# Loads by tile and half, PSUM second operands, magnitudes transposed with the activations, and rounded FFN weights transposed by DMA

## The chip, the cores and the metric

One program runs on all 8 cores of one Trainium2 chip. Each core takes 512 of the 4,096 tokens and no core talks to another. The metric is the time of one execution in device microseconds, that of the slowest core. The engines are PE (TensorE), DVE (VectorE), ACT (ScalarE), POOL (GpSimd) and SP (SyncE, which here only issues DMAs and waits).

## The reference, cut to what matters

```
# x [4,1024,256], ctx [4,77,256]; 16 heads of 16; HID = 1024
def attn(query, kv):
    Q, K, V = (a @ W.T + b for ...)
    weights = softmax(Q K^T / sqrt(16))
    return (weights V) @ Wo.T + bo
def block_quant(v):                       # blocks of 32 along the last axis
    e = floor(log2(max(max|block|, 2**-126)))
    scale = exp2(e - 3)
    return round(v / scale) * scale
def ffn(x):
    h = block_quant(x) @ block_quant(w_fc).T + b_fc
    h = gelu(h)                           # the exact one
    return block_quant(h) @ block_quant(w_proj).T + b_proj
x = x + attn(layernorm(x), ctx)
return x + ffn(layernorm(x))
```

## The kernel before, in words

The 512 tokens of a core are four tiles t of 128 (NT = 4); the attention takes them as two halves u of 256. Every engine has its own program, written out by hand in its order; the engines meet in semaphores, so an instruction whose semaphore is late holds up all that stands behind it on its engine.

Stages. **Front**: layer norm 1 of a tile is statistics on DVE (`ln1_stats`, `ln1_moments`, `ln1_add_eps`), a power of -0.5 on POOL (`root1`) and a scaling on DVE (`ln1`); PE transposes it (`x_transpose`), ACT copies it out of PSUM (`x_copy`), PE projects keys and queries (`keys`, `q_project`). **Attention**: 8 tiles of scores per half go through PE only for their row maxima (`max_scores`), which DVE takes (`maxima`, L984); the maxima are transposed (`max_transpose`, L448) and subtracted inside the score matmuls (`scores`), ACT takes the exponentials, DVE makes the low parts (`p_low`, L977), PE forms the values (`pv`). **Output projection and layer norm 2** (`wo_project`, `residual1`, `ln2_*`), whose root is again on POOL (`root2`, `root_power`). **FFN**: `ffn1`, `gelu`, the block maxima of the hidden half (`hid_block_max`, L946), their exponents (`hid_scale`, `hid_magnitudes`), rounding (`round_hid`, L226, shared by POOL and DVE), transposes on PE, `ffn2`, `residual2` (L1102) and the store.

Rounding is done by adding a magnitude m (a power of two made from the block's maximum) and subtracting it again, so that the addition drops the low bits. For the hidden activations the subtraction is left out: hq holds value plus magnitude, and ffn2 takes the magnitudes' part off again with one more matmul of the magnitudes (`mag_spread`, `added_transpose`, `added_copy`) against `neg_wsum`, the summed second weights (`weight_sums`, L577).

The FFN weights are rounded in the kernel: DVE makes maxima and magnitudes by half (`weight_block_max`, `weight_scale` L1058, `weight_magnitudes` L950), POOL adds and subtracts them by quarter (`round_weights`, L324 and L327), eight quarters in all, and PE transposes each half of each matrix (`weight_transpose`, L534, 8 blocks at a time into one PSUM bank), which ACT copies out (`weight_copy`). All loads stand at the head of the queues of SP and ACT; only the three small bias rows (`b_rows`, which wait for `bias_parts` on POOL) and `w_proj` come later.

Of the kernel before, what the change touches and what calls it, by code (L numbers as in the profile page):

```python
# [25 lines left out]
ALU = mybir.AluOpType  # L26
# [8 lines left out]
P = 128  # L35
# [19 lines left out]
MC = HID // P  # L55
WARM = 16
# [10 lines left out]
POOL_BLOCKS = [24, 24, 24, 16]  # L67
POW_F32 = 2.0 ** (23 - 1 - M_BITS + 1)
POW_BF16 = 2.0 ** (7 - M_BITS)
assert 0 < REST <= SLOT and GH * SLOT == P and HB * SUB == P  # L70

CTX_COLS = KEYS
ID32, RMASK = 0, P
C32 = P + GH + 2
ID16, HMASK = 0, P
FOLD_AT = P - P // MC
NEG_ID = P + GH
C16 = NEG_ID + P
# [3 lines left out]
def xattn_ffn(nc, x, ctx, wk, wq, wv, wo, bias, row_bias, w_fc, w_proj, const32, const16, fold16, select, out):  # L82
    es = ExitStack()
    with es:
# [12 lines left out]
        ident_bf, head_mask, neg_ident = c16[:, 0:P], c16[:, HMASK:HMASK + GH], c16[:, NEG_ID:]  # L97
# [3 lines left out]
        wkT, wqT, wvT, woT = (sb(n, [P, KC, D]) for n in ("wkT", "wqT", "wvT", "woT"))  # L101
# [52 lines left out]
        x_mag = sb("x_mag", [P, NT, NB])  # L154
# [3 lines left out]
        h_mag = sb("h_mag", [P, NT, HB])  # L158
# [26 lines left out]
        s_wt, s_wc = (sem(n) for n in ("weights_transposed", "weights_copied"))  # L185
# [3 lines left out]
        s_mv1, s_rs1, s_mv2, s_rs2 = (sem(n) for n in ("ln1_moments_ready", "ln1_root_ready", "ln2_moments_ready", "ln2_root_ready"))  # L189
# [12 lines left out]
        s_hT, s_hTc, s_9T, s_9Tc = (sem(n) for n in ("hq_transposed", "hqT_copied", "added_transposed", "added_copied"))  # L202
# [18 lines left out]

        def rounded_hid(engine, t, blocks):
# [3 lines left out]
            return engine.tensor_tensor(hq[:, t, cols].rearrange("p (b k) -> p b k", k=BLK), hid[:, t, cols].rearrange("p (b k) -> p b k", k=BLK),  # L226
# [14 lines left out]
        def _(sp):  # L241
            for name, dst, src in (("x0", x_in[:, 0:2, :], x[:, 0:2, :]), ("wk", wkT[:, :, :], wk), ("x1", x_in[:, 2:4, :], x[:, 2:4, :]),
# [3 lines left out]
                if name == "sel":  # L246
                    sp.wait_ge(s_pad, 1)
# [14 lines left out]
        def _(pool):  # L262
# [15 lines left out]
            def root1(u):  # L278
                root(mv1, rstd1, 2 * u, 2, s_mv1, u + 1, s_rs1)
# [1018 lines left out]
```

## Time and profile before

| what | us |
|---|---|
| time before, median of 3 runs | 68.86 (68.76 to 70.39) |
| time of the profiled execution | 68.74 |
| its span on the slowest core (core 3) | 67.2 |
| spans of the 8 cores | 64.5 to 67.2 |
| busy on core 3: PE, DVE, POOL, ACT | 55.2, 51.2, 38.8, 36.0 |

The span is the time from the first to the last instruction of a core; the execution's time is 1.54 us more. From the page of core 3, the 40 slices of its span (1.68 us each), a digit being the busy share in tenths:

```profile
PE   0899019997999979989999999999898759894930
DVE  2810646968997999998999667688989999999230
ACT  0070206129046874353335969589977839965800
POOL 4200051979708999996859986978740718671000
PEclk9999999559999999999999999999999999999999
```

Two engines are near full through the middle. The second half of the row of DVE is full from slice 29 to 36, the FFN. PEclk shows that TensorE's granted clock of core 3 was at its lower level in two slices of the front; on the other seven cores it was at the upper one throughout.

### The profile page before, as it was taken

The page shows a single profiled execution, that of the slowest core. Times are in us where ns is not written, and L with a number is a line of the kernel's source. Part 1 is how long each engine was busy: PE and PEld are TensorE (multiplying, and loading weights), DVE is VectorE, ACT ScalarE, POOL GpSimd, SP SyncE. Part 2 cuts the span into 40 slices and gives each one's busy share as a digit, 9 for nine tenths or more (in the row PEclk, how much of TensorE's full clock was granted, in tenths as well). Part 3 has the DMA queues.
Part 4 walks back from the last instruction along what each step waited for, and adds up shares of the span by engine and source line. Part 5 has one row for each costly group of instructions (what it writes and reads, how often), then busy time and mean ns, then how long its engine had stood idle before and what let it go on. Part 6 is the DMA issues. An engine that isn't in the chain of part 4 may idle for free.

```text
span 67.2 us, 1665 instructions; the slowest of 8 cores (64.5 to 67.2 us)
## 1 busy us (share of the span) xinstructions
PE 55.2 (82%) x463; PEld 39.8 (59%) x463; DVE 51.2 (76%) x126; ACT 36.0 (54%) x76; POOL 38.8 (58%) x58
## 2 busy tenths in 40 slices
PE   0899019997999979989999999999898759894930
PEld 0333019764777748669999798966362235774820
DVE  2810646968997999998999667688989999999230
ACT  0070206129046874353335969589977839965800
POOL 4200051979708999996859986978740718671000
PEclk9999999559999999999999999999999999999999
DMA  0296999860039400000000000000000000002222
GB/s 0 66 148 177 333 280 182 324 244 2 4 80 395 166 0 5 0 0 5 10 0 0 0 0 0 0 10 0 0 5 0 0 0 0 0 10 78 78 78 78
DMA packets 2744, 4.63 MB, mean 69 GB/s; under 512 B 658, under 2 KB 1568, under 8 KB 2608
## 3 DMA queue, kind: packets, MB, share of 16 engines
q1 hardware_dynamic: 2132, 4.31, 21.1%
q10 hardware_dynamic: 604, 0.23, 1.7%
q8 instruction: 4, 0.07, 0.4%
q14 instruction: 4, 0.03, 0.1%
HBM read 4.00 MB, written 0.52 MB: 67 GB/s over the span
## 4 chain that ended last, share of the span: by engine, by line
PE 58%; DVE 13%; issue 9%; DMA 9%; ACT 4%; POOL 1%; DVEq 0%; ACTq 0%; POOLq 0%
DMA x_in<-x 9%; PE ps L414 8%; PE ps L521 5%; PE ps L491 5%; PE ps L442 4%; PE ps L534 3%; PE ps L466 3%; PE ps L614 3%; DVE h_mag L946 2%; PE ps L468 2%; PE ps L469 2%; PE ps L467 2%; DVE xq L1043 2%; DVE hq L226 2%; PE ps L567 2%
## 5 line engine op out<-in xcount | busy, mean ns | idle before, releaser
L268 POOL TENSOR_TENSOR rstd<-mv,neg_half 128x1 f32<-128x1 f32 (+1 forms) x6 | 3.6, 604 | 9.6 <-DVE mv L967 8.4
L792 ACT ACTIVATE prob<-ps 128x512 f32<-128x512 f32 x10 | 6.0, 598 | 5.8 <-PE ps L469 5.6
L226 POOL TENSOR_TENSOR hq<-hid,h_mag 128x768 bf16<-128x768 f32 (+1 forms) x4 | 5.5, 1372 | 5.7 <-DVE h_mag L950 5.7
L984 DVE TENSOR_REDUCE neg_max<-ps 128x4 bf16<-128x308 f32 x16 | 6.9, 470 | 1.2 <-PE ps L442 1.2
L977 DVE TENSOR_TENSOR p_lo<-prob 128x512 bf16<-128x512 f32 x6 | 7.2, 1193 | 0.0
L388 PE MATMUL ps<-idle 128*128 128x512 bf16 x16 | 5.0, 478 | 1.9 <-DVE idle L1115 1.9
L324 POOL TENSOR_TENSOR wf_nat<-wf_nat,w_mag 128x512 f32<-128x512 f32 x4 | 4.6, 1158 | 2.2 <-DVE w_mag L950 2.2
L414 PE MATMUL ps<-xnT,wqT 128*128 128x256 f32 x16 | 5.8, 516 | 0.0
L466 PE MATMUL ps<-q_hi,kb_hi 128*128 128x256 bf16 x20 | 5.4, 272 | 0.0
L835 ACT ACTIVATE hqT<-ps 128x512 bf16<-128x512 bf16 x8 | 4.7, 601 | 1.4 <-PE ps L602 1.4
L469 PE MATMUL ps<-maxT,sel 128*128 128x256 bf16 x20 | 5.5, 273 | 0.0
L468 PE MATMUL ps<-q_hi,kb_lo 128*128 128x256 bf16 x20 | 5.5, 272 | 0.0
L467 PE MATMUL ps<-q_lo,kb_hi 128*128 128x256 bf16 x20 | 5.4, 272 | 0.0
L946 DVE TENSOR_REDUCE h_mag<-hid 128x16 f32<-128x512 f32 x8 | 5.2, 675 | 0.0
L324 POOL TENSOR_TENSOR wp_nat<-wp_nat,w_mag 128x512 f32<-128x512 f32 x4 | 4.6, 1157 | 1.0 <-DVE w_mag L950 1.0
L813 ACT ACTIVATE hid<-ps 128x512 f32<-128x512 f32 x8 | 4.7, 601 | 0.9 <-PE ps L567 0.9
L327 POOL TENSOR_TENSOR wf_q<-wf_nat,w_mag 128x512 bf16<-128x512 f32 x4 | 4.5, 1114 | 0.9 <-POOL wf_nat L324 0.5
L442 PE MATMUL ps<-kb_hi,q_hi 128*128 128x256 bf16 (+1 forms) x32 | 4.1, 233 | 0.9 <-DVE neg_max L984 0.5
L327 POOL TENSOR_TENSOR wp_q<-wp_nat,w_mag 128x512 bf16<-128x512 f32 x4 | 4.5, 1114 | 0.6
L567 PE MATMUL ps<-wfT,xqT 128*128 128x512 bf16 x16 | 4.8, 378 | 0.0
L614 PE MATMUL ps<-wpT,hqT 128*128 128x256 bf16 x32 | 4.6, 272 | 0.0
L780 ACT ACTIVATE q_hi<-ps,b_in 128x256 bf16<-128x256 f32 x4 | 1.9, 476 | 5.1 <-PE ps L414 5.1
(136 smaller groups left out, 160.9 us busy)
## 6 DMA issues: line engine op xcount, KB each, us to landing
wf_nat<-w_fc SPq DMA_DIRECT2D x2, 512.0 KB, 10.0
wp_nat<-w_proj SPq DMA_DIRECT2D x1, 1024.0 KB, 5.3
x_in<-x SPq DMA_DIRECT2D x2, 256.0 KB, 6.4
out<-y SPq DMA_DIRECT2D x4, 128.0 KB, 1.8
wkT<-wk SPq DMA_DIRECT2D x1, 256.0 KB, 6.5
wqT<-wq SPq DMA_DIRECT2D x1, 256.0 KB, 7.3
wvT<-wv SPq DMA_DIRECT2D x1, 256.0 KB, 7.8
woT<-wo SPq DMA_DIRECT2D x1, 256.0 KB, 10.1
```

What stands on the lines that cost most here:

```text
L226: return engine.tensor_tensor(hq[:, t, cols].rearrange("p (b k) -> p b k", k=BLK), hid[:, t, cols].rearrange("p (b k) -> p b k", k=BLK), h ...
L324: g.tensor_tensor(w, w, m, ALU.add).then_inc(s_wadd, 1)
L327: g.tensor_tensor(dst, w, m, ALU.subtract).then_inc(s_wq, 1)
L414: i = mm(ps[:, Q0 + n, 0:HALF], wqT[:, k, n * P:(n + 1) * P], xnT[:, k, half(u)], start=(k == 0), stop=(k == KC - 1))
L442: last = mm(dst[:, :, keys], q_hi[:, c // 2, tok(2 * u + i)], k[:, 4 * (c % 2):4 * (c % 2) + 4, :], start=True, stop=True)
L466: mm(dst, kb_hi[:, g, cols], q_hi[:, g, half(u)], start=True, stop=False)
L467: mm(dst, kb_hi[:, g, cols], q_lo[:, g, half(u)], start=False, stop=False)
L468: mm(dst, kb_lo[:, g, cols], q_hi[:, g, half(u)], start=False, stop=False)
L469: i = mm(dst, sel[:, at:at + P], maxT[:, half(u)], start=False, stop=True)
L614: i = mm(dst, hqT[:, t, m, :], wpT[:, m, :], start=False, stop=(m == MC - 1))
L977: v.tensor_tensor(p_lo[:, u, units, :], prob[:, u, units, :], p_hi[:, u, units, :], ALU.subtract).then_inc(s_plo, 1)
L984: v.tensor_reduce(neg_max[:, 2 * u + i, 4 * c:4 * c + 4], ps[:, max_bank(u, s), 0:4 * KEYS].rearrange("p (h k) -> p h k", h=4), AX.X, ALU. ...
```

## The change

What it does, in the order of the program:

- **Loads.** x comes as tile 0, tile 1 and tiles 2 and 3; wk and wq by halves of their outputs, interleaved. The float32 constants are no longer loaded: ACT widens them from the bfloat16 ones and makes the negated identity (`widen_constants`). On SP the bias rows move ahead of `w_fc`, `select`, `wo` and `fold`, which were at the head.
- **Front.** Layer norm 1 goes by tile 0, tile 1, tiles 2 and 3. The masked key blocks of group 0 move from DVE to POOL, `bias_parts` ahead of them. Tiles 2 and 3 are transposed after four of the score tiles. `rest_values` loses two small copies to POOL.
- **Weights.** `weight_transpose` (PE) and `weight_copy` (ACT) are gone. SP issues four DMA transposes from SBUF to SBUF, one as soon as two quarters are rounded; `ffn1` and `weight_sums` wait for them.
- **Magnitudes.** Each small chain maximum, scale, exponent goes through separate tensors with a spare column and rows of three, in place of one tensor in place. For tiles 2 and 3 the magnitudes of x are written to PSUM, and so is the second half of the hidden activations of tiles 2 and 3 (`hid_half`), so that `add_x`, `round_x` and `round_hid` there have one SBUF operand and one in PSUM.
- **Layer norm 2.** `ln2_add_eps` moves from DVE to POOL, ahead of the root.
- **FFN tail.** The magnitudes stand ahead of the hidden activations in `hq` and are transposed and copied with the first half (5 blocks, then 4); `added_transpose` and `added_copy` are gone. POOL rounds 16 of 32 blocks of tile 2 (24 before); the magnitudes of tile 3 are made in one piece; `residual2(0)` moves behind all rounding.

```diff
-POOL_BLOCKS = [24, 24, 24, 16]
+LN1_TILES = [[0], [1], [2, 3]]
+POOL_BLOCKS = [24, 24, 16, 16]
+IN_PSUM = [2, 3]
...
+            for name, dst, src in (("x0", x_in[:, 0, :], x[:, 0, :]), ("x1", x_in[:, 1, :], x[:, 1, :]),
+                                   ("wk0", wkT[:, 0], wk[:, 0]), ("wq0", wqT[:, 0], wq[:, 0]), ("wk1", wkT[:, 1], wk[:, 1]), ("wq1", wqT[:, 1], wq[:, 1]),
+                                   ("x23", x_in[:, 2:4, :], x[:, 2:4, :]), ("wv", wvT[:, :, :], wv)):
                 sp.dma_start(dst, src).then_inc(ld[name], 16)
 
             sp.wait_ge(s_bpart, 4)
             sp.wait_ge(s_pad, 2)
             for n in range(3):
                 sp.dma_start(b_rows[n:n + 1, :].rearrange("o (m n) -> o m n", m=BIAS_ROWS), b_part[n][:, :]).then_inc(ld_rows, 16)
+            for name, dst, src in (("wf0", wf_nat[:, 0:HID], w_fc[:, 0:HID]), ("sel", sel[0:H, :], select), ("wf1", wf_nat[:, HID:], w_fc[:, HID:]),
+                                   ("wo", woT[:, :, :], wo), ("fold", fold[:, :], fold16)):
+                sp.dma_start(dst, src).then_inc(ld[name], 16)
             sp.dma_start(wp_nat[:, :], w_proj).then_inc(ld["wp"], 16)
+            for f in range(2):
+                sp.wait_ge(s_wq, 2 * f + 2)
+                sp.dma_start_transpose(wfT[:, 4 * f:4 * f + 4, :, :].rearrange("p m k n -> p (m k) n"),
+                                       wf_q[:, 4 * f:4 * f + 4, :].rearrange("p m d -> p (m d)")).then_inc(s_wft[f], 16)
+            for f in range(2):
+                sp.wait_ge(s_wq, 2 * f + 6)
+                sp.dma_start_transpose(wpT[:, f, :, :], wp_q[:, f, :]).then_inc(s_wpt[f], 16)
...
+        def hid_half(t, f):
+            return ps[:, F1_0 + 2 * (t % 2) + 1, :] if f and t in IN_PSUM else hid[:, t, f * 512:(f + 1) * 512]
...
             def weight_sums():
-                pe.wait_ge(s_wc, 4)
+                for half_done in s_wpt:
+                    pe.wait_ge(half_done, 16)
...
             def ln2_magnitudes(t):
                 dve.wait_ge(s_dve, done["xs", t])
-                exponent(x_mag[:, t, :]).then_inc(s_xmag, 1)
+                if t in DVE_X:
+                    dve.wait_ge(s_attn, NT)
+                exponent(own_mag(t) if t in DVE_X else x_mag[:, t, :], x_thin[:, t]).then_inc(s_xmag, 1)
+            def own_mag(t):
+                return ps[:, HT0 + t % 2, 0:NB + 1]
...
+            def hid_scale(t):
+                dve.wait_ge(s_dve, done["h", t, 1])
+                done["hs", t] = step(scaled(h_thin[:, t], h_max[:, t, :], TINY, POW_BF16, ALU.max, ALU.mult))
```

The order of the queues, at three places. On SP the program before has these rows from the fourth load on (names are those of the tiles, the numbers the shape):

```order
L248 DMA wqT<-wq 128x512
L248 DMA sel<-select 16x1280
L248 DMA wvT<-wv 128x512
L248 DMA wf_nat<-w_fc 128x1024 x2
L248 DMA woT<-wo 128x512
L248 DMA fold<-fold 128x240
L253 DMA b_rows<-b_part 1x14x128 x3
L254 DMA wp_nat<-w_proj 128x2048
L257 DMA out<-y 128x256 x4
```

and the changed one these:

```order
L267 DMA wvT<-wv 128x512
L272 DMA b_rows<-b_part 1x14x128 x3
L275 DMA wf_nat<-w_fc 128x1024
L275 DMA sel<-select 16x1280
L275 DMA wf_nat<-w_fc 128x1024
L275 DMA woT<-wo 128x512
L275 DMA fold<-fold 128x240
L276 DMA wp_nat<-w_proj 128x2048
L279 DMA_TRANSPOSE wfT<-wf_q 128x8x128 x2
L283 DMA_TRANSPOSE wpT<-wp_q 128x8x128 x2
L286 DMA out<-y 128x256 x4
```

All of `w_fc` now stands behind the bias rows, and four transposes stand ahead of the stores. On DVE, the front of the program before, from the last statistics of tiles 2 and 3 on (mv is the mean and variance, neg_max the row maxima, w_mag the weights' magnitudes):

```order
L967 TENSOR_SCALAR mv<-mv 128x2
L1098 TENSOR_TENSOR kb_hi<-k_hi,c 128x512
L1098 TENSOR_TENSOR kb_hi<-k_hi,c 128x8x13
L1090 SCALAR_TENSOR_TENSOR k_lo<-ps,b_in,k_hi 128x77 x2
L943 TENSOR_SCALAR xn<-x_in,mv,rstd 128x256 x2
L984 TENSOR_REDUCE neg_max<-ps 128x4 x2
L946 TENSOR_REDUCE w_mag<-wf_nat 128x32
L984 TENSOR_REDUCE neg_max<-ps 128x4
L1058 TENSOR_SCALAR w_mag<-w_mag 128x32
L984 TENSOR_REDUCE neg_max<-ps 128x4 x5
```

and of the changed one:

```order
L948 TENSOR_SCALAR xn<-x_in,mv,rstd 128x256 x2
L1099 SCALAR_TENSOR_TENSOR k_lo<-ps,b_in,k_hi 128x77
L971 BN_STATS stats<-x_in 128x6 x2
L976 BN_AGGR mv<-stats 128x2 x2
L981 TENSOR_SCALAR mv<-mv 128x2
L1099 SCALAR_TENSOR_TENSOR k_lo<-ps,b_in,k_hi 128x77
L998 TENSOR_REDUCE neg_max<-ps 128x4 x2
L948 TENSOR_SCALAR xn<-x_in,mv,rstd 128x256 x2
L998 TENSOR_REDUCE neg_max<-ps 128x4 x2
L951 TENSOR_REDUCE w_max<-wf_nat 128x32
L998 TENSOR_REDUCE neg_max<-ps 128x4
L960 TENSOR_SCALAR w_thin<-w_max 128x3x11
```

The key blocks are gone from DVE, and the first weight maxima (which wait for the first half of `w_fc`) stand behind four tiles of maxima and ahead of the other four. On DVE again, the end of the program before:

```order
L946 TENSOR_REDUCE h_mag<-hid 128x16 x2
L1076 TENSOR_SCALAR h_mag<-h_mag 128x16 x2
L950 TENSOR_SCALAR h_mag<-h_mag 128x16 x2
L1102 TENSOR_TENSOR y<-ps,x 128x256
L226 TENSOR_TENSOR hq<-hid,h_mag 128x256
L226 TENSOR_TENSOR hq<-hid,h_mag 128x512
L1102 TENSOR_TENSOR y<-ps,x 128x256 x3
```

and of the changed one:

```order
L951 TENSOR_REDUCE h_max<-hid 128x16
L951 TENSOR_REDUCE h_max<-ps 128x16
L960 TENSOR_SCALAR h_thin<-h_max 128x3x11
L964 TENSOR_SCALAR h_mag<-h_thin 128x33
L247 TENSOR_TENSOR hq<-ps,h_mag 128x512 x2
L1104 TENSOR_TENSOR y<-ps,x 128x256 x4
```

Two small instructions and one residual are gone from between the last maxima and the last rounding, and both roundings read PSUM.

## Rows read from the trace of the kernel before

**Rows 1.** Span and mean granted clock of two of the cores.

```profile
core 1: 66.9 us, clock 1.000
core 3: 67.2 us, clock 0.975
```

**Rows 2.** Timeline of DVE, core 1: start, length, line, what, idle before.

```profile
6.90 0.75 DVE L957 BATCH_NORM_STATS2 stats<-x_in 128x6 f32<-128x256 f32 x2 [3.29 <-DMA x_in<-x]
...
9.24 0.73 DVE L943 TENSOR_SCALAR xn<-x_in,mv,rstd 128x256 f32<-128x256 f32 x2 [0.96 <-POOL rstd L268]
...
11.56 1.72 DVE L1098 TENSOR_TENSOR kb_hi<-k_hi,c 128x512 bf16<-128x512 bf16 x2 [0.29 <-ACT k_hi L776]
...
15.13 1.20 DVE L946 TENSOR_REDUCE w_mag<-wf_nat 128x32 f32<-128x1024 f32 x1
...
16.64 1.06 DVE L1058 TENSOR_SCALAR w_mag<-w_mag 128x32 f32<-128x32 f32 x1
17.62 2.00 DVE L984 TENSOR_REDUCE neg_max<-ps 128x4 bf16<-128x308 f32 x5
```

**Rows 3.** Timeline of POOL, core 1: key blocks, first and last of four bias parts.

```profile
12.07 1.42 POOL L293 TENSOR_TENSOR kb_hi<-k_hi,c 128x512 bf16<-128x512 bf16 x2
13.44 0.28 POOL L305 CAST b_part<-b_f 14x128 bf16<-14x128 f32 x1
...
14.84 0.41 POOL L311 TENSOR_TENSOR b_part<-b_rest,b_part 14x128 bf16<-14x128 f32 x1
```

**Rows 4.** Timeline of SP's queue, core 1: DMA issues, start and length.

```profile
15.38 2.50 SPq L253 DMA_DIRECT2D b_rows<-b_part  x3
17.93 0.56 SPq L254 DMA_DIRECT2D wp_nat<-w_proj  x1
```

**Rows 5.** DMA issues, core 1: count, KB each, median us to landing.

```profile
wp_nat<-w_proj SPq DMA_DIRECT2D x1, 1024.0 KB, 5.5
...
out<-y SPq DMA_DIRECT2D x4, 128.0 KB, 1.9
```

**Rows 6.** Chain of waits that ended last, core 3: start, length, piece.

```profile
28.86 0.27 PE ps L448 x2
...
39.32 0.45 PE ps L534 x8
...
49.06 1.03 PE ps L577 x8
...
64.61 0.42 DVE y L1102
```

**Rows 7.** Timeline of DVE, core 3, attention to end.

```profile
23.23 0.89 DVE L1113 COPY v_rest<-c 128x8 f32<-128x8 f32 x1
...
47.86 0.64 DVE L950 TENSOR_SCALAR x_mag<-x_mag 128x8 int32<-128x8 int32 x1
...
49.04 0.48 DVE L1038 SCALAR_TENSOR_TENSOR xn<-xc,rstd,x_mag 128x256 f32<-128x256 f32 x1 [0.49 <-DVE x_mag L950]
...
52.88 1.40 DVE L1043 TENSOR_TENSOR xq<-xn,x_mag 128x256 bf16<-128x256 f32 x1
...
58.79 0.62 DVE L1076 TENSOR_SCALAR h_mag<-h_mag 128x16 f32<-128x16 f32 x2
...
59.44 0.28 DVE L950 TENSOR_SCALAR h_mag<-h_mag 128x16 int32<-128x16 int32 x2
...
59.65 0.42 DVE L1102 TENSOR_TENSOR y<-ps,x 128x256 f32<-128x256 f32 x1
...
59.99 1.70 DVE L226 TENSOR_TENSOR hq<-hid,h_mag 128x256 bf16<-128x256 f32 x2
```

**Rows 8.** Timeline of POOL, core 3: last weight quarter, x of tile 1.

```profile
42.76 1.05 POOL L327 TENSOR_TENSOR wp_q<-wp_nat,w_mag 128x512 bf16<-128x512 f32 x1
...
47.86 0.61 POOL L336 TENSOR_TENSOR xq<-xn,x_mag 128x256 bf16<-128x256 f32 x1
```

**Rows 9.** Groups by form, core 3: busy us, mean ns of one, idle before.

```profile
L1002 DVE TENSOR_TENSOR x<-ps,x_in 128x256 f32<-128x256 f32 x4 | 1.7, 425 | 0.8 <-PE ps L521 0.7
```

More of the change, by code:

```diff
@@ L55 @@
 MC = HID // P
+H_CHUNKS = [range(0, 1 + MC // 2), range(1 + MC // 2, 1 + MC)]
+WB = MC * D // BLK // 2
 WARM = 16
@@ L225, in rounded_hid @@
             shape = [P, blocks.stop - blocks.start, BLK]
[L226 removed]
+            src = hid_half(t, 1) if blocks.start == HB // 2 else hid[:, t, cols]
+            return engine.tensor_tensor(hq[:, t, P:][:, cols].rearrange("p (b k) -> p b k", k=BLK), src.rearrange("p (b k) -> p b k", k=BLK),
                                         h_mag[:, t, blocks].unsqueeze(2).to_broadcast(shape), ALU.add)
@@ L313, in value_ones @@
             def value_ones():
-                pool.wait_ge(ld["c32"], 16)
+                pool.wait_ge(s_const, 1)
                 g.tensor_copy(v_main[:, :, 2 * DH:], parity.unsqueeze(1).to_broadcast([P, PAIRS, 2])).then_inc(s_zero, 1)
+                for n in range(G):
+                    g.tensor_copy(v_rest[:, n, :, 2 * DH:], row_mask.rearrange("p (j i) -> p j i", i=2)).then_inc(s_zero, 1)
             quarters = [0]
@@ L649, in _ @@
             q_minus_high(0, 0)
+            q_minus_high(0, 1)
+            max_scores(0, 2)
+            max_scores(0, 3)
             x_transpose(2)
             x_transpose(3)
-            q_minus_high(0, 1)
-            for s in range(2, 5):
-                max_scores(0, s)
+            max_scores(0, 4)
             q_project(1, 0)
@@ L1125, in _ @@
             ln1_add_eps(1)
-            k_high_blocks()
+            ln1(0)
+            ln1(1)
             k_low(0)
+            ln1_stats(2)
+            ln1_moments(2)
+            ln1_add_eps(2)
             k_low(1)
-            ln1(1)
             maxima(0, 0)
             maxima(0, 1)
+            ln1(2)
+            maxima(0, 2)
+            maxima(0, 3)
             weight_block_max(0, 0)
-            maxima(0, 2)
+            maxima(0, 4)
             weight_scale(0, 0)
-            for s in range(3, 8):
+            for s in range(5, 8):
                 maxima(0, s)
@@ L1277, in chunks, with halves @@
         return laid(w.reshape(KC, P, -1).transpose(1, 0, 2))
+    def halves(w):
+        return laid(w.reshape(KC, P, G, P).transpose(1, 2, 0, 3))
     x, ctx = np.asarray(x).reshape(CORES, P, NT, D), np.asarray(ctx_1024)
```

342 lines of the change are left out of this document (154 added, 188 removed).

## The prediction, made before the changed kernel ran

> **What bounds the kernel now.** I read the spans of the cores first. They differ by their front alone: core 1 has a late first load, core 3 the same and a spell at the lower clock (mean 0.975), and they end at 66.9 and 67.2 us [rows 1]. So the front is worked out on core 1, where the clock doesn't blur it, and everything behind it on core 3, whose times the page has.
>
> Then the timelines and the chain of waits, stage by stage. In the front DVE starts when x lands (6.90), scales the first pair at 9.24, spends 1.72 us on key blocks from 11.56 (while POOL does the other group's, so one blocks the other), and reaches the first weight maxima at 15.13; the last five tiles of maxima end at 17.62 + 2.00 = 19.62 [rows 2, 3]. To the second transpose of maxima at 28.86 on core 3 DVE is the one that is full. From there PE carries the chain through scores, values, projections and weight transposes up to the FFN [rows 6]. From 49.04 DVE is full again, up to the two last roundings, which end at 59.99 + 1.70 = 61.69 [rows 7]; transposes, copies and matmuls end with the last residual at 64.61 + 0.42 = 65.03 [rows 6]. The reader should see in rows 7 how many DVE instructions last far longer than their kind: 0.89 for a copy of 8 columns, 0.64 for 8 integers, 1.40 for a rounding of 256 columns. Each overlaps a POOL instruction. The residual add of 256 columns with one operand in PSUM never does that: four of them at a mean of 425 ns [rows 9].
>
> **Front: 0 gained.** Tile 1 lands, by the same bytes, about when the pair did (6.90); it can't be far earlier. One tile in place of two saves one statistics and one scaling instruction, half of 0.75 and of 0.73 [rows 2]: some 0.6 us with the gaps, so POOL is free at 8.5 or so. There the bias parts now stand first, 13.44 to 15.25 = 1.8 us [rows 3]: 10.4. The key blocks of group 0 follow, 1.42 [rows 3]: 11.9. Score tiles can so start at 12.5 (behind the second projection), two rounds of maxima, a scaling of 0.8 and two more rounds (0.40 each, from 2.00 for five [rows 2]) bring DVE to the weight maxima at 15.3, about as before (15.13), but with four tiles of maxima left where six were. That would end at 15.3 + 1.20 + 4 x 0.40 + 0.2 = 18.3, 1.3 us earlier than 19.62, also because the 1.06 us scaling that POOL blocked at 16.64 [rows 2] is now of a form made to avoid that.
>
> But its data are late. SP issues w_fc's first half behind the three bias rows: they are ready at 10.4, and take 2.50 us to issue [rows 4], so 12.9. 512 KB lands, between 1.9 us for 128 KB and 5.5 us for 1,024 KB, after some 3.5 [rows 5]: 16.4. DVE waits 1.1 us at 15.3, with four tiles of maxima queued behind, which the transpose of maxima on PE waits for, and POOL's first quarter waits for the magnitudes. What the front wins it loses there: 19.4 against 19.62. I take 0. Ends: 1.3 gained if the half lands by 15.3 (1.9 us, the small transfer's time, would do it [rows 5]); 1.3 lost if the split loads, with twice the packets, land tile 1 one to one and a half us later. The spell at the lower clock gives core 3 0.3 us over core 1 [rows 1]; with PE's idle time ahead of the first transpose shorter I don't expect it, but count nothing for it.
>
> **Attention: 0.7 gained.** The small copies leave DVE, among them the 0.89 us one at 23.23 [rows 7]; they lie inside the stretch in which DVE is full, ahead of 28.86 [rows 6]. I take 0.7 of it, as maxima also wait for PE there. Ends 0 and 1.3 (both copies and one blocked magnitude step).
>
> **Weight transposes on DMA.** PE loses four groups of eight, about 0.45 us each in the chain [rows 6], 1.8 in all, and ACT its four copies. That is not 1.8 off the end: x of tile 0 is rounded by POOL, behind the last weight quarter, which ends at 42.76 + 1.05 = 43.81 [rows 8], and POOL takes over four small additions from DVE. So most of PE's 1.8 us turns into waiting for POOL, and I count it only in the next part. In return the last transpose has to land before `weight_sums`, at 49.06 [rows 6], with ffn1 of tile 1 behind it on PE, which ACT and then DVE wait for. From 43.81 that is 5.2 us of cover. The first three have six us each to themselves: four halves from 19.62 [rows 2] to 43.81. No row shows a DMA transpose. Nearest below is the lone store of 128 KB, 1.9 us, and for 256 KB by the same line some 2.4 [rows 5]; above, the 1,024 KB load, 5.5 us. The queue is empty there, so I take under 5.2 us and a cost of 0.
>
> The Trainium skill (DMA: Bandwidth & Descriptors, section Latency and other measured facts) puts the effective rate of a DMA transpose at 261 to some 400 GB/s, an estimate of 1 us of transfer for 256 KB beside the fixed part. By it the cost would be 0 as well, with 2 us more of cover; no row here can say.
>
> The same page of the Trainium skill speaks against it in the table of instruction times at the end of the section Why a DMA increments its semaphore by 16 and not by 1: on generations up to this one a transpose from SBUF to SBUF costs its issuer 32 cycles per tile (262,144 for 8,192), since each tile is pushed alone. By that the issue itself could take microseconds; this is the second rival below.
>
> **FFN on DVE: 2.8 gained.** Terms, all on DVE's own stretch:
> - Entry. `add_x(2)` at 49.04 comes after a 0.64 us step that was blocked (two of its kind last 0.28 together at 59.44 [rows 7]) and 0.49 idle: some 0.95. PE's 1.8 us and the earlier ACT let it start sooner, but x of tile 1 leaves POOL at 47.86 + 0.61 = 48.47 [rows 8] as before, and feeds the next gelu. I take 0.75.
> - The blocked rounding, 1.40 with both operands in SBUF, becomes 0.42 with one in PSUM [rows 7, 9]: 0.98.
> - Tile 3's four small steps, from 58.79 to 59.72, become two, half the time: 0.93 - 0.45 = 0.48 [rows 7].
> - `residual2(0)` moves behind the roundings: 59.99 - 59.65 = 0.34 [rows 7].
> - The last two roundings, 1.70 for 256 + 512 columns [rows 7], become two of 512 columns in PSUM. At 0.42 for 256 [rows 9] and about one column a ns, 0.67 each: 1.34, 0.36 gained.
>
> Sum 2.9. The end, 65.03 - 61.69 = 3.34, stays: ACT loses four small copies and gets longer ones (640 columns). ACT becomes the next to be late, since three copies stand at the end; I take off 0.1. Ends: 1.4 if ACT or POOL's rounding takes over halfway, 3.6 if the whole 0.95 and some of ACT's work come through.
>
> **Sum.** 68.74 (profiled; the median is 68.86) - 0 - 0.7 - 2.8 = 65.2 us.
>
> **Rivals.**
> 1. Front opens (0.15): w_fc lands in time, 1.3 us more: 63.9. For it: the bus is free by then, so a half may land as fast as the small store; against: bias parts and 2.50 us of issues move along.
> 2. A DMA transpose takes long, the rival that ends slower (0.1). Up to 5.2 us are covered. If only its latency is long, each us above is lost, and the 3.5 are eaten at 8.7 us. If they also run one after the other, they pile up from 6 us or so each: at 8 us each, from 25.6 (the first half, 6 us behind 19.62), the last lands at 57.6, 8.5 behind 49.06: 73.7. Against: an empty queue, 256 KB.
> 3. Front loses (0.15): split loads land tile 1 later, by 1.3: 66.5.
> 4. The FFN only wins its blocked instruction and the end (0.15), 1.4 in place of 2.8, as POOL carries `root2` with its four additions, or ACT is late: 66.6.
> 5. Nothing to measure (0.08), within 2%: two of the losses together, 68.
>
> **How the numbers follow.** My case has 0.37: 64.4 to 66.0. Measurement tells 2% from no change: faster means below 67.5. Cases 1, 3, 4 and mine lie below it, 0.82; some of 2 and 5 within, 0.1; slower 0.08. The range leaves out the long transposes and the very best: 63.3 to 67.5.
>
> **What would show it.** Front: DVE idle ahead of the first weight maxima, waiting for w_fc, 1 us. Attention: no DVE copy for v_rest, second transpose of maxima 0.7 us closer to the first. Transposes: time from issue to landing under 5.2 us, PE not idle ahead of `weight_sums`. FFN: roundings from PSUM at 0.42 and 0.67 us beside a busy POOL, DVE's stretch ending 3 us sooner after the last weight quarter. It is wrong if PE waits for a transpose, if tile 1 lands after 8 us, or if ACT is full in the last 6 us.

## The result, and the profile after

| | before | after |
|---|---|---|
| time, median (lowest to highest) | 69.62 us (68.76 to 70.41) | 70.86 us (69.81 to 72.3) |
| ratio, 95% interval | 1 | 1.0153 (1.0107 to 1.0199) |
| profiled execution: time, span | 68.74, 67.2 us | 69.92, 68.3 us |

65.2 us was predicted, with a range of 63.3 to 67.5. The changed kernel is 1.5% slower, clear of the noise but inside 2%. (Some executions have one die at a lower clock; medians here run over all executions of a kernel, ratios leave those out, and where they left too few there is no ratio.)

Spans and granted clocks of five cores after:

```profile
core 0: 67.0 us, clock 0.975
...
core 3: 62.5 us, clock 1.000
...
core 5: 66.9 us, clock 1.000
core 6: 68.3 us, clock 0.970
core 7: 65.0 us, clock 1.000
```

They spread over 5.8 us. Core 3 has 62.5 us, where it had 67.2 before [rows 1]; but before it had a late first load and a spell at the lower clock, so not all of that is the change. What the slow cores lose lies in the front of the program. On core 6, the slowest: SP's queue, then DVE, then PE (start, length, line, what, idle before and who ended it):

```profile
10.25 2.54 SPq L272 DMA_DIRECT2D b_rows<-b_part  x3
12.84 0.53 SPq L275 DMA_DIRECT2D wf_nat<-w_fc  x1
```

```profile
14.32 0.85 DVE L998 TENSOR_REDUCE neg_max<-ps 128x4 bf16<-128x308 f32 x2
19.60 1.22 DVE L951 TENSOR_REDUCE w_max<-wf_nat 128x32 f32<-128x1024 f32 x1 [4.42 <-DMA wf_nat<-w_fc]
```

```profile
22.60 0.27 PE L492 MATMUL ps<-c,neg_max 128*128 128x128 bf16 x2 [3.64 <-DVE neg_max L998]
```

w_fc's first half is issued at 12.84 and lands 6.66 us later (chain of waits of core 6: start, length):

```profile
12.84 6.66 DMA wf_nat<-w_fc
```

DVE stands still for 4.42 us with four tiles of maxima behind it, and PE for 3.64. Then the clock falls. The stretches of core 6 (busy us and count of PE, PEld, DVE, ACT, POOL; then the granted clock, the busy share of the DMA engines, GB/s):

```profile
16.00:20.00 4.00, 2.96 (x24) 2.10 (x23) 0.40 (x1) 0.95 (x2) 1.34 (x3) 1.00 0.93 203
20.00:24.00 4.00, 1.40 (x7) 1.08 (x8) 3.86 (x9) 0.86 (x4) 1.16 (x2) 0.91 0.97 327
24.00:28.00 4.00, 4.00 (x29) 3.02 (x28) 2.33 (x8) 2.25 (x5) 3.64 (x4) 0.66 0.12 43
```

0.66 means 1.2 GHz for two thirds of that stretch and 2.4 for the rest. While the half is on its way (the first line) the DMA engines are 0.93 busy, yet they move only 203 GB/s, and seven other cores read the same kind of data. That these reads are what slows it is likely, but no run isolates it. From issue to landing the first half took 4.0 us (core 3) to 6.8 (core 1), and the second up to 8.0 (core 2). The DMA issues of core 6 (KB each, median us to landing):

```profile
wf_nat<-w_fc SPq DMA_DIRECT2D x2, 512.0 KB, 6.9
wp_nat<-w_proj SPq DMA_DIRECT2D x1, 1024.0 KB, 10.3
...
wfT<-wf_q SPq DMA_TRANSPOSE x2, 3.9
wpT<-wp_q SPq DMA_TRANSPOSE x2, 3.1
```

w_proj took 5.5 us in the kernel before [rows 5]; here it is 10.3, behind w_fc, wo and fold. In the kernel before the same view has w_fc itself too, issued there among the first loads, with the same row on core 1 and in the page of core 3:

```profile
wf_nat<-w_fc SPq DMA_DIRECT2D x2, 512.0 KB, 10.0
```

The Trainium skill (HBM Reference, section Specifications (TRN2)) says that the two cores of a pair share the bandwidth of one memory domain, about 358 GB/s each; the 327 GB/s of the middle stretch are near that, the 203 are not explained by it.

Three stretches of every core tell where the time went: the start of the first maxima of w_fc; from there to the end of tile 1's rounded x (POOL's last step for x); from there to the end of the last residual. For core 3 before, the second stretch ends with the last of [rows 8], 47.86 + 0.61 = 48.47.

| | first w_fc maxima | to x of tile 1 | to the last residual |
|---|---|---|---|
| before, all cores | 13.0 to 16.1 | 32.3 to 33.1 | 16.0 to 16.6 |
| after, all cores | 15.1 to 19.6 | 30.2 to 31.4 | 15.05 to 15.07 |
| before, core 3 | 16.11 | 32.36 | 16.56 |
| after, core 6 | 19.60 | 31.40 | 15.07 |

The last two rows give the result: +3.49 - 0.96 - 1.49 = +1.04 us, beside 1.1 us between the two spans. Cores 3, 4, 5 and 7 take 30.2 us in the middle and cores 0, 1, 2 and 6 31.3 to 31.4. Core 2 waits 1.9 us more for w_fc's second half; on the other three the clock falls.

DVE on core 3 after, from the rounding of x beside POOL to the end:

```profile
49.19 0.41 DVE L1058 TENSOR_TENSOR xq<-xn,ps 128x256 bf16<-128x256 f32 x1
...
54.63 1.29 DVE L247 TENSOR_TENSOR hq<-ps,h_mag 128x512 bf16<-128x512 f32 x2
...
59.90 0.42 DVE L1104 TENSOR_TENSOR y<-ps,x 128x256 f32<-128x256 f32 x1 [0.67 <-PE ps L638]
```

The first two answer to 1.40 and 1.70 us in [rows 7]: both are as short as forecast (0.42 and 1.34). But from the last rounding (55.92) to the end (60.32) it is 4.40 us, and was 3.34. ACT shows that end, with PE's waits beside it:

```profile
55.80 0.70 ACT L847 ACTIVATE hqT<-ps 128x640 bf16<-128x640 bf16 x1 [0.76 <-PE ps L621]
56.40 0.30 ACT L842 ACTIVATE hq<-h_mag 128x128 bf16<-128x128 f32 x1
56.60 0.59 ACT L847 ACTIVATE hqT<-ps 128x512 bf16<-128x512 bf16 x1
57.49 0.70 ACT L847 ACTIVATE hqT<-ps 128x640 bf16<-128x640 bf16 x1 [0.30 <-PE ps L621]
58.36 0.60 ACT L847 ACTIVATE hqT<-ps 128x512 bf16<-128x512 bf16 x1 [0.17 <-PE ps L621]
```

```profile
56.95 0.44 PE L621 MATMUL ps<-c,hq 128*128 128x128 bf16 x5 [0.59 <-ACT hq L842]
```

Four copies start between 55.80 and 58.36, and among them stands tile 3's spread, for which PE waits 0.59 us though its magnitudes were ready at 54.7.

### The profile page after: what moved, and what is told of

The parts are those of the page before. It is cut to its first block, busy times and chain, and to the rows that moved or that the text cites. A ratio compares the mean times of both kernels' runs of the same rounds, so it can differ in the third digit from the quotient of the medians.

```text
span 68.3 us, 1598 instructions; the slowest of 8 cores (62.5 to 68.3 us)
## 1 busy us (share of the span) xinstructions
PE 53.5 (78%) x431; PEld 38.3 (56%) x431; DVE 44.5 (65%) x121; ACT 32.9 (48%) x70; POOL 41.4 (61%) x67
## 4 chain that ended last, share of the span: by engine, by line
PE 37%; DMA 17%; POOL 14%; issue 12%; DVE 7%; SPq 4%; ACT 3%; POOLq 1%; DVEq 0%; ACTq 0%
DMA wf_nat<-w_fc 10%; DMA x_in<-x 7%; PE ps L638 4%; SPq L272 4%; PE ps L510 3%; PE ps L512 3%; PE ps L511 3%; PE ps L513 3%; DVE neg_max L998 3%; PE ps L621 3%; PE ps L535 2%; POOL hq L247 2%; PE ps L486 2%; PE ps L661 2%; POOL rstd L303 2%
## 5 line engine op out<-in xcount | busy, mean ns | idle before, releaser
L430 PE MATMUL ps<-idle 128*128 128x512 bf16 x16 | 5.7, 537 | 1.9 <-DVE idle L1116 1.9
L847 ACT ACTIVATE hqT<-ps 128x640 bf16<-128x640 bf16 (+1 forms) x8 | 5.2, 648 | 1.3 <-PE ps L621 1.2
L991 DVE TENSOR_TENSOR p_lo<-prob 128x512 bf16<-128x512 f32 x6 | 5.6, 941 | 0.0
L951 DVE TENSOR_REDUCE w_max<-wf_nat 128x32 f32<-128x1024 f32 x2 | 2.4, 1216 | 4.4 <-DMA wf_nat<-w_fc 4.4
L317 POOL TENSOR_TENSOR rstd<-mv,neg_half 128x1 f32<-128x1 f32 (+1 forms) x3 | 1.9, 624 | 5.3 <-DVE mv L981 5.3
L364 POOL TENSOR_TENSOR wp_nat<-wp_nat,w_mag 128x512 f32<-128x512 f32 x4 | 5.1, 1271 | 0.0
L458 PE MATMUL ps<-xnT,wqT 128*128 128x256 f32 x16 | 4.4, 396 | 0.6 <-ACT xnT L781 0.5
L430 PEld LDWEIGHTS ps<-idle 128*128 128x128 bf16 x16 | 2.0, 129 | 5.1 <-issue 4.6
L829 ACT ACTIVATE hid<-ps 128x512 f32<-128x512 f32 x6 | 3.6, 598 | 2.2 <-PE ps L594 2.1
L951 DVE TENSOR_REDUCE h_max<-hid 128x16 f32<-128x512 f32 x6 | 4.1, 677 | 0.5 <-ACT hid L829 0.5
## 6 DMA issues: line engine op xcount, KB each, us to landing
wp_nat<-w_proj SPq DMA_DIRECT2D x1, 1024.0 KB, 10.3
```

The source lines that it names most:

```text
L364: g.tensor_tensor(w, w, m, ALU.add).then_inc(s_wadd, 1)
L430: mm(ps[:, PV0, :], idle[:, 0:P], idle[:, :], start=True, stop=True)
L951: return v.tensor_reduce(dst, src.rearrange("p (b k) -> p b k", k=BLK), AX.X, ALU.max, apply_absolute_value=True)
```

## The experiments

### w_fc ahead of the wait for the bias parts

```
-                                   ("x23", ...), ("wv", ...)):
+                                   ("x23", ...), ("wv", ...), ("wf0", ...), ("wf1", ...)):
                 sp.dma_start(dst, src).then_inc(ld[name], 16)
             sp.wait_ge(s_bpart, 4)
...
-            for name, dst, src in (("wf0", ...), ("sel", ...), ("wf1", ...), ("wo", ...), ("fold", ...)):
+            for name, dst, src in (("sel", ...), ("wo", ...), ("fold", ...)):
```

> The changed kernel with one edit: both halves of w_fc are issued right behind wv, ahead of SP's wait for the bias parts; sel, wo and fold stay behind the bias rows. Theory A (the lateness of w_fc is the loss): the DVE idle time ahead of the first weight maxima (4.4 us on core 6, 1.1 us on core 3) is gone, these maxima start at 15.2 us or earlier on every core, no core falls to the lower clock near 22 to 25 us, and from the maxima to the last residual it takes what core 3 of the changed kernel took, 60.32 - 15.06 = 45.3 us. With 2.2 us behind the last residual and 1.6 outside the span: 64.3 us, 0.93 of the kernel before. Theory B (the front only waits for something else next, for x or the second projection, since the same bytes now come in the same window): weight maxima at 17 us or later, 66 to 67 us. Theory C (the loss is in the FFN, w_fc's wait is covered): 69 us or more.

66.91 us median, lowest 65.75; ratio to the kernel before 0.946 (0.934 to 0.959). No core waits for w_fc any more. The middle takes 30.9 us on all eight cores, the last stretch 15.05. So theory A holds, with 1.5 to 2.6 us less gained than it said. The maxima start at 14.2 to 18.2 us, not by 15.2: on core 5 tile 1 of x, issued with tile 0, landed at 7.7 us. PE waited 2.35 us for that tile's scaling, and then its clock fell (granted 0.85, 0.50 and 0.79 in the three stretches of 2 us from 10 to 16):

```profile
9.16 0.41 PE L448 MATMUL ps<-c,xn 128*128 128x128 f32 x2 [2.35 <-DVE xn L949]
...
11.12 1.77 PE L459 MATMUL ps<-xnT,wqT 128*128 128x256 f32 x4
```

(1.10 us is the same group of four at full clock, on core 0.) On core 1 tile 1 came at the same time, 7.7 us, the clock stayed up, and the maxima start at 16.2: the fall costs core 5 the other 2.0 us. Theory B's mechanism is there for a part of it, with another load than w_fc; theory C is out.

### w_fc behind the wait, but ahead of the bias rows

```
             sp.wait_ge(s_pad, 2)
+            for name, dst, src in (("wf0", ...), ("wf1", ...)):
+                sp.dma_start(dst, src).then_inc(ld[name], 16)
             for n in range(3):
                 sp.dma_start(b_rows[n:n + 1, :]...
```

> The changed kernel with one edit: both halves of w_fc are issued behind SP's wait for the bias parts, but ahead of the three issues of bias rows. It takes away the 2.5 us of issues and keeps the wait. Theory A: w_fc is issued 2.5 us earlier on each core (8.3 to 10.3 us in place of 10.9 to 12.8), and lands at least as much earlier; of core 6's 4.4 us of idle DVE 1.9 are left or fewer, and the spell at the lower clock goes with it: 66.0 us, between the changed kernel and the one with w_fc quite in front. Theory B (the memory is shared by eight cores, and w_fc lands when the bandwidth is there, whatever its issue): issue to landing grows by as much as the issue moves, 69.5 us.

68.75 us median, lowest 66.76, no ratio. w_fc is now issued at 8.7 to 11.7 us, and the wait for its first half is gone on seven cores and 0.7 us on core 4. The slowest core of the profile (68.1 us, clock 0.950) is slow for another reason: its tile 1 of x landed at 8.0 us. The times lie between the two theories, but the landing decides: theory B wanted it to take longer by as much as the issue moved, and it took less, 4.3 to 4.9 us on seven cores and 6.1 on core 4 (median of the two halves), where the changed kernel had 5.1 to 7.1. So taking away the three issues of [rows 4] is nearly enough, with SP's wait for POOL kept.

### The same lateness, put into the kernel before

```
-                                   ("wf0", ...), ("wf1", ...),
                                    ("wo", ...), ("fold", ...)):
...
+            for f in range(2):
+                sp.dma_start(wf_nat[:, f * HID:(f + 1) * HID], w_fc[:, f * HID:(f + 1) * HID]).then_inc(ld[f"wf{f}"], 16)
...
             root1(0)
+            bias_parts()
             value_ones()
             root1(1)
             k_high_blocks()
-            bias_parts()
```

> The kernel before with one part of the change alone: w_fc's halves are issued behind the bias rows, and POOL makes the bias parts right behind the first root, as in the change. Theory A: POOL's root ends at 6.7 to 9.2 us, the parts 1.8 us later, the rows' issues 2.5 us behind that, so that w_fc is issued at 11 to 13.5 us and lands 4 to 7 us later, at 16 to 20 us. DVE comes to the first maxima of w_fc at 13.0 to 16.1 us and waits for it there with the maxima of six tiles behind: 3 us slower on the late cores, 72.5 us, and some cores with the lower clock behind it. Theory B (landing follows the bandwidth, not the issue; in the kernel before fewer things wait): 70.5 us or less.

The edit has two parts: w_fc goes behind the bias rows, and POOL makes the bias parts between its two roots. 77.37 us, all four runs between 76.74 and 77.75; ratio 1.114 (1.102 to 1.127). 7.4 us, more than twice what theory A gave. On core 7:

```profile
11.70 0.78 POOL L306 CAST b_part<-b_f 14x128 bf16<-14x128 f32 x1 [2.48 <-DMA b_f<-row_bias]
```

```profile
14.15 2.51 SPq L252 DMA_DIRECT2D b_rows<-b_part  x3
16.70 1.02 SPq L254 DMA_DIRECT2D wf_nat<-w_fc  x2
```

```profile
22.42 1.22 DVE L947 TENSOR_REDUCE w_mag<-wf_nat 128x32 f32<-128x1024 f32 x1 [4.27 <-DMA wf_nat<-w_fc]
...
29.98 0.86 DVE L985 TENSOR_REDUCE neg_max<-ps 128x4 bf16<-128x308 f32 x2 [2.44 <-PE ps L443]
```

POOL first waits for the bias itself, which moves w_fc's issue to 16.70. It also moves the root of tiles 2 and 3, which stands behind the bias parts, to 14.13, and DVE's scaling of them to 14.92. Every core runs at half clock for a while (mean clocks 0.887 to 0.932), and not all of it comes from w_fc: on cores 2 and 6 the clock is already at 0.84 and 0.91 in the stretch from 12 to 14 us, where PE waits 2.2 us for that scaling, and DVE begins to wait for w_fc only at 15.7 and 15.8. So these two parts cost the kernel before 11% when they come alone, but the 7.4 us are not the price of a late w_fc by itself.

### Maxima of the scores ahead of those of the weights

w_fc stays as late as in the changed kernel.

```
-            weight_block_max(0, 0)
-            maxima(0, 4)
-            weight_scale(0, 0)
-            for s in range(5, 8):
+            for s in range(4, 8):
                 maxima(0, s)
+            weight_block_max(0, 0)
+            weight_scale(0, 0)
             weight_magnitudes(0, 0)
```

> The changed kernel, w_fc as late as it is there, with one edit on DVE: the four last tiles of maxima of the first group stand ahead of the first weight maxima, not behind them. On the cores where w_fc is late, PE then has its transpose of maxima and goes on, in place of 3.2 to 3.6 us of idle time that the lower clock follows. Theory R (the wait costs twice: POOL's quarters start late, and, on cores 0, 1 and 6, the clock falls and adds the 1.3 us by which these cores take longer from the weight maxima to the first residual, 21.5 us beside 20.2): the first POOL quarter starts no earlier, but no core falls to the lower clock at 22 us, 68.6 us. Rival S (POOL's chain of quarters alone sets the time from there): the same 69.9 us. Rival T (the maxima of weights come later on the cores where w_fc is in time): 70.5 us.

69.53 us median, lowest 67.55, no ratio; 1.3 us under the changed kernel's median, which was taken beside another set of runs. w_fc's maxima start at 17.4 to 20.6 us, but on core 6 PE now has its transpose of maxima at 19.54, and keeps the full clock:

```profile
19.54 0.27 PE L492 MATMUL ps<-c,neg_max 128*128 128x128 bf16 x2
```

The first POOL quarter starts at 19.3 to 22.6 us (18.2 to 22.7 in the changed kernel). From there to x of tile 1 it takes 27.1 us on five cores, core 6 among them, which took 28.3 in the changed kernel, and 27.9 to 28.0 on the other three. Between 14 and 32 us only core 4 shows a fall of the clock (0.63 and 0.52 from 24 to 28 us). That is theory R as a mechanism; its 68.6 us lies within what was measured, 67.6 to 70.2, which is too wide to tell it from S by the times alone.

### Tile 3's spread ahead of tile 2's copy

With w_fc ahead.

```
+            mag_spread(3)
             hq_copy(2, 0)
-            mag_spread(3)
             hq_copy(2, 1)
```

> The kernel with w_fc ahead of the wait, and one more edit: ACT spreads tile 3's magnitudes (0.30 us) ahead of the copy of tile 2's first transposed half, not behind it. In the changed kernel PE waits 0.59 us for this spread at 56.95 us of core 3, and from DVE's last rounding to the last residual it takes 4.40 us where it took 3.34 before. Theory D (the order on ACT is what makes the end longer): 0.6 us faster than the kernel with w_fc ahead alone, 63.7 us, with 3.8 us from the last rounding to the last residual. Rival E (the longer end comes from the split of 640 and 512 columns, which PE must transpose and ACT copy one behind the other): PE's wait moves to the next copy, 0.2 us or less.

65.62 us median, lowest 65.17; ratio 0.941 (0.929 to 0.952). From the last rounding to the end it takes 4.10 us in place of 4.40, on every core: 0.3 us, half of what theory D said. PE's wait of 0.59 becomes one of 0.28 for the copy of tile 2's first part, so rival E had half of it.

### Two more moves at the end

```
             hq_copy(0, 1)
+            mag_spread(2)
             hq_copy(1, 0)
-            mag_spread(2)
...
+            hq_transpose(2, 0)
             ffn2(1, 0)
-            hq_transpose(2, 0)
```

> The kernel with w_fc ahead and tile 3's spread moved, and two more moves at the end: ACT spreads tile 2's magnitudes ahead of the copy of tile 1's first transposed part, and PE transposes tile 2's first part ahead of tile 1's first half of ffn2. In the run before it PE transposes that part at 54.60 us of core 2, while POOL had rounded it by 53.5 and the spread ended at 53.9; its copy on ACT at 55.14 comes after 0.56 us of idle time, and four copies are left behind it up to the end. Theory D (the order of PE and ACT makes the end longer): the copy starts some 0.6 us earlier, and the end comes 0.5 us earlier, 3.6 us from the last rounding to the last residual (4.10 in the run before, 3.34 in the kernel before). Rival E (four copies of 512 and 640 columns take the time whatever the order, since the last rounding must come first): the end stays within 0.1 us.

66.51 us median, lowest 65.26; ratio 0.952 (0.940 to 0.963). 3.72 us from the last rounding to the end on seven cores, 0.38 less again (3.83 on core 0). The times of the two kernels don't part: the front of core 0 (span 65.9 us, clock 0.972, first POOL quarter at 20.8 us where the others have 17.6 to 19.5) took more than was won. The gain is read from the stretch alone.

### Gelu's output of tiles 2 and 3 in SBUF again

```
-IN_PSUM = [2, 3]
+IN_PSUM = []
```

> The kernel with w_fc ahead and tile 3's spread moved, with one part of the change undone: gelu writes the second halves of tiles 2 and 3 to SBUF, and DVE rounds them from there. This is the term of 0.36 us for the last two roundings (1.70 us before, 1.29 us now for two of 512 columns with one operand in PSUM), and also whatever POOL loses beside them. Theory I (an operand in PSUM keeps DVE and POOL from blocking each other): the two roundings last 2 us or more, as long as POOL's of 1.05 us each beside them, and the end comes 0.7 to 1.0 us later. Rival J (nothing is blocked here, only the columns count): 1.3 us as now, no change within 0.2 us.

67.78 us median, lowest 66.69; ratio 0.975 (0.953 to 0.997). The two roundings on DVE last longer, as theory I says (core 1):

```profile
54.23 2.15 DVE L247 TENSOR_TENSOR hq<-hid,h_mag 128x512 bf16<-128x512 f32 x2
```

1.29 before this edit. But from tile 1's x to the last residual it is 14.76 us, the same as without the edit (14.76): DVE ends 0.85 us later and the end behind it is 0.85 shorter, 3.25. So neither theory had it. DVE's last roundings are faster in PSUM and, with this order on PE and ACT, don't set the end. In the profiled execution what is lost lies in the front, which this edit doesn't touch: the first POOL quarter starts between 17.4 and 20.4 us, and on three cores the clock is 0.974 or less.

### DVE's own magnitudes of x in SBUF again

```
             def own_mag(t):
-                return ps[:, HT0 + t % 2, 0:NB + 1]
+                return x_mag[:, t, :]
```

> The kernel with w_fc ahead and tile 3's spread moved, with one part of the change undone: the magnitudes of x that DVE itself uses (tiles 2 and 3) stay in SBUF in place of PSUM. Theory I: the rounding of x beside a POOL rounding of 1.48 us lasts 1.40 again where it lasts 0.41, the term of 0.98 us, and the end comes 0.5 to 1.0 us later. Rival K (DVE waits for PE and ACT in this stretch in any case, 0.98 us was never on the path): DVE's instruction gets longer and the end stays within 0.2 us.

67.5 us median; ratio 0.981 (0.976 to 0.987). DVE on core 1:

```profile
49.20 1.40 DVE L1059 TENSOR_TENSOR xq<-xn,x_mag 128x256 bf16<-128x256 f32 x1
```

0.41 with the operand in PSUM. The stretch to the last residual takes 15.56 us, 0.80 more. The 0.98 us term is real, and 0.8 of it reaches the end: theory I. The instruction is long only beside POOL: the same rounding of tile 2, from the same operands while POOL is idle, lasts 0.42 us. (The median is 1.9 us higher; the stretch explains 0.8 of it.)

### Each DMA transpose twice

With w_fc ahead: a first transpose into a spare tile, and the real one when that has landed.

```
+                sp.dma_start_transpose(twice[:, :, :], wf_q[:, 4 * f:4 * f + 4, :]...).then_inc(s_twice, 16)
+                sp.wait_ge(s_twice, 16 * f + 16)
                 sp.dma_start_transpose(wfT[:, 4 * f:4 * f + 4, :, :]...
```

> The kernel with w_fc ahead of the wait, with each of the four DMA transposes run twice one behind the other: first into a spare tile, then, when that has landed, into its own. It measures the slack of the transposes. From the last rounded quarter (40.29 us on core 3 of the changed kernel) to the weight sums (45.84) there are 5.5 us, and one transpose takes 3.1 to 3.9 us from issue to landing. Theory F (single transposes are covered, with 1 to 2 us to spare): two take about 7 us, the sums come 1.3 us later, and of that up to 1.3 us reach the end: 64.5 to 65.6 us. Rival G (they are not covered even now, the sums wait for the last one in the kernel with w_fc ahead): 3.3 us more, 67.6 us. Rival H (they have far more slack than the rows show): no change, 64.3 us.

72.13 us median, lowest 70.19, no ratio. That is 4.4 us above the lowest of the kernel with w_fc ahead, where theory F allowed 1.3 and G 3.3. Two cores show what the transposes did. Core 1, where PE waits 1.26 us, and core 0, where it waits 2.75:

```profile
51.75 1.03 PE L612 MATMUL ps<-wpT,fold 128*128 128x256 bf16 x8 [1.26 <-DMA wpT<-wp_q]
```

```profile
48.05 1.86 PE L612 MATMUL ps<-wpT,fold 128*128 128x256 bf16 x8 [2.75 <-DMA wpT<-wp_q]
```

On core 1 the last stretch is 1.0 us longer, as F says. On core 0 the last transpose takes 4.6 us and not 3.1, PE stands longer, and the eight sums then run at half clock: the stretch is 3.8 us longer. So a single transpose is covered, by an estimated 1.8 us (3.1 added, 1.26 waited), and going over by 1.3 costs 1.0 but by 2.7 costs 3.8. The rest of the 4.4 us is not theirs: on cores 1 and 3, the slowest of the profile, the middle stretch takes 32.6 us where it took 30.9, with a lower clock between 10 and 22 us, ahead of the first transpose.

### DMA transposes alone in the kernel before

```
+            for f in range(2):
+                sp.wait_ge(s_wq, 2 * f + 2)
+                sp.dma_start_transpose(wfT[:, 4 * f:4 * f + 4, :, :]...).then_inc(s_wft[f], 16)
...
-            weight_transpose(0, 0)
...
-            weight_copy(0, 0)
```

> The kernel before with one part of the change alone: the weights transposed by four DMAs in SBUF (POOL rounds w_proj's quarters in the order 0, 1, 2, 3). PE loses four groups of eight transposes, ACT four copies of 1.02 us. Theory N (x of tile 0 and 1 waits for POOL's last weight quarter, which nothing here moves): from the last quarter to tile 1's rounded x it stays 4.7 us, add_x(2) of DVE starts 0.2 us earlier at most, 0.2 to 0.5 us gained, 69.3 us beside a kernel before of 69.7. Rival O (the relief of PE and ACT is worth what they lose, since they carry the chain from the scores to the first ffn1): 1.5 us or more gained. Rival P (the last transpose lands too late, or its packets hold up others): slower by 0.5 us or more, with PE idle ahead of the weight sums.

69.85 us median beside 69.98 for the kernel before; no ratio. The last stretch takes 16.0 us on all cores, where it was 16.0 on two and 16.5 on six. Against that, from POOL's first quarter to x of tile 1 it takes 28.7 us on five cores, where it was 28.3. One thing that changed there is that a quarter now stands beside a DVE step of 32 elements, which lasts 1.02 us in place of 0.17 on core 4:

```profile
32.74 1.02 DVE L928 TENSOR_SCALAR w_mag<-w_mag 128x32 int32<-128x32 int32 x1
```

On cores 1, 3 and 5 this stretch is 0.8 to 2.2 us longer still, since POOL waits for ACT's copy of the values; on core 1 the values wait 2.15 us on PE for the bias rows. Why the rows come late there stays open. Theory N: relieving PE and ACT buys nothing here, as POOL's chain of quarters decides when x of tiles 0 and 1 is ready.

### One load for tiles 0 and 1

```
-            for name, dst, src in (("x0", x_in[:, 0, :], x[:, 0, :]), ("x1", x_in[:, 1, :], x[:, 1, :]),
+            for name, dst, src in (("x0", x_in[:, 0:2, :], x[:, 0:2, :]),
```

> The kernel with w_fc ahead and tile 3's spread moved, with the loads of x's tiles 0 and 1 put together again, 256 KB in one DMA. In the profiles so far tile 0 lands at 3.7 to 5.0 us, but tile 1, issued 0.5 us behind, at anything from 4.7 to 8.0 us; the pair in the kernel before landed at 4.3 to 7.0 us. Where tile 1 is late, PE is idle 1.5 to 2.4 us and on some cores falls to the lower clock (1.77 us in place of 1.10 for four matmuls). Theory L (the split makes tile 1 late): the pair lands at 4.3 to 7.0 again, the slowest core is 0.5 to 1 us faster, and no core falls to the lower clock in the front. Rival M (the lateness is the shared memory's, whatever the cut; the split only gives tile 0 earlier): tile 0 at 5 to 7 us, the slowest core the same within 0.3 us or slower.

68.13 us median over ten runs, lowest 65.81; no ratio. The pair lands at 4.4 to 5.1 us on six cores and at 7.05 and 7.35 on two; cut in two, tile 1 was late on two to four cores. Of rival M that much holds: a late load comes without the cut too, so the cut is not its cause. That the shared memory is, no run shows. Nor is the cut shown to be worthless: the median without it is 2.5 us higher, the lowest 0.6.

### w_fc behind tile 1's landing

With both moves at the end.

```
+                if name == "wf0":
+                    sp.wait_ge(ld["x1"], 16)
                 sp.dma_start(dst, src).then_inc(ld[name], 16)
```

> The kernel with w_fc ahead and both moves at the end, and one more: SP waits until tile 1 of x has landed before it issues w_fc. In the profiles with w_fc ahead tile 1 lands at 7.0 us or later on two to four of eight cores. Theory Q (w_fc's packets, 1 MB on each of eight cores, are what holds tile 1 up): tile 1 lands by 6 us on all cores, the weight maxima start at 15.2 us or earlier everywhere, 64.3 us. Rival M (tile 1 is held up by what is issued right behind it, wk, wq, x of tiles 2 and 3, wv, or by the other cores' loads of these): tile 1 is late on some cores as before, 65.3 us or more, and w_fc is still there in time.

66.29 us median, lowest 65.35; ratio 0.943 (0.939 to 0.947). Tile 1 is late again on cores 1 (7.7 us), 6 (7.3) and 3 (6.6), and w_fc in time everywhere: rival M. What holds tile 1 up on a core or two of each profile stays open: none of these edits changes it.

## Why the prediction was wrong

- **Front, 0 gained: this step failed.** Its path was right: w_fc is issued behind three issues of bias rows (12.84 us on core 6; 12.9 was forecast), DVE arrives at 15.2 (15.3), four tiles of maxima wait. The term mis-sized is the landing, 3.5 us drawn from one store and one load of the kernel before [rows 5]. It took 4.0 to 6.8 us, 6.66 on core 6, and DVE's wait became 4.4 us, not 1.1. The upper end of this term was never drawn: with the 1,024 KB row itself, 5.5 us, the half lands at 18.4, and the sum is 67.2. Nor was the row of the same load used, 10.0 us for a half of w_fc (median of the two), shown above. That one stood in a queue of first loads and is no measure of a later issue, but it says that size alone doesn't set the landing. The rival that was to end slower was priced on another mechanism.
- **The clock: missed.** The prediction counts nothing for the lower clock. Behind PE's wait for the maxima it comes on three cores, 1.1 to 1.2 us each in the middle stretch. With the maxima first and w_fc as late as before, it stays away on seven cores. Reading its price from two spans (0.3 us, [rows 1]) was too little also for the kernel before: core 3 starts the first weight maxima 1.0 us behind core 1, though x landed there within 0.1 us of the same time.
- **Attention, and the four tiles saved: right in size, the path only in part.** 0.7 and 1.3 were forecast behind the first weight maxima, 2.0 together. With w_fc there in time it is 33.0 - 30.9 = 2.1 us, 1.2 of it ahead of POOL's first quarter and 0.9 behind. The 0.7 was to come from a DVE full up to the second transpose of maxima. But the chain of waits of core 3 after runs through POOL's quarters, unbroken from 18.15 to 45.26 us. Before, POOL stood still among them, 2 us in all on core 3 up to the last quarter; the longest of these waits:

```profile
35.04 1.05 POOL L324 TENSOR_TENSOR wp_nat<-wp_nat,w_mag 128x512 f32<-128x512 f32 x1 [0.78 <-DVE w_mag L950]
```

  No run moves the small copies alone, so how much of the 0.9 is theirs stays open.
- **Weight transposes, cost 0: right.** 3.1 to 3.9 us from issue to landing against 5.2 of cover (5.5 on core 3 after), and PE doesn't wait. The issue is not free: 1.23 us on SP's queue in the run with two each, beside 0.43 for a plain load. The table of the Trainium skill (DMA: Bandwidth & Descriptors, section Why a DMA increments its semaphore by 16 and not by 1) has the issuer of a transpose pay for each tile on generations before the newest; the trace agrees that a transpose costs its issuer more, and no run here shows whether it pays by the tile. The rival built on long transposes (73.7 us) took 8 us for each, twice what they took or more.
- **FFN, 2.8 gained: this step failed in its end.** From tile 1's x to the last rounding DVE gained 13.2 - 10.7 = 2.5 us, of 2.9 in the sum of its terms. "The end, 3.34, stays" is wrong: it grew to 4.40, and 1.5 was left of 2.8. The blocked rounding brought 0.8 of its 0.98. The 0.36 of the last two roundings brought nothing: undone, the end stays. There PE and ACT are the bound: each rounding that DVE brings earlier meets a spread and copies of 640 columns, which the order of ACT puts in the way. "ACT becomes the next to be late" was said, and priced at 0.1. Three moves in the order of PE and ACT, in two runs, gave 0.7 back.
- **Split loads of x: tile 1 as forecast.** DVE has tile 0 at 3.7 to 4.8 us and tile 1 at 4.7 to 7.3; the pair came at 4.3 to 7.0.
- **The rivals.** The fourth (FFN only 1.4) is what the FFN did. The fifth, two losses together, has the right verdict (within 2%) at 68 us, 2.9 below the measured median. None had w_fc late by more than its forecast.

The best kernels here are the changed one with w_fc in front of the wait and the spread of tile 3 moved: 65.62 us, 0.941 (0.929 to 0.952) of the kernel before, and 65.17 at its lowest, about the 65.2 that was predicted for the change without these edits.

## What to carry to other kernels

When a load moves behind other issues on its queue, look first for its own row in the trace, price its landing by the slowest load seen while all cores read, and draw that as an end of the range: the wait grows by all of it, and everything queued behind waits too. An idle stretch of PE costs twice where the clock falls behind it, so put work that PE needs ahead of work that waits for a load. When an engine's last steps get shorter, look at who is next in the chain before counting the gain; here the last roundings were not on the path at all.

## What the runs showed of the hardware

- The first half of w_fc, 512 KB, took 4.0 to 6.8 us from issue to landing while eight cores loaded, with the DMA engines 0.93 busy at 203 GB/s on the slowest core. In the run that issues it ahead of the bias rows, a half took 4.3 to 4.9 us on seven cores and 6.1 on one (median of the two).
- A wait of PE of 3.1 to 3.6 us was followed by half clock (cores 0, 1, 6 of the changed kernel), one of 2.9 us was not (core 5). In other runs shorter ones were: 2.75 us with two transposes, 2.35 us with w_fc ahead (core 5). So the length of one wait doesn't decide it.
- A DMA transpose of 256 KB in SBUF holds SP's queue 1.2 to 1.3 us in most issues, and lands after 3.1 to 3.9 us; on three cores of the run with two each the last one took 4.6 to 4.8.
- A DVE rounding of 256 columns with both operands in SBUF takes 1.40 us beside a POOL rounding of 1.48, and 0.42 while POOL is idle; with one operand in PSUM it takes 0.41 beside POOL. Two of 512 columns take 2.15 and 1.29.
